# Reloading one image of each quad through GpSimd's queue in a group norm and depthwise convolution kernel

## Chip, cores and metric

The kernel runs on one core of a Trainium2 chip. The metric is the device time of one execution in microseconds (us). The kernel before takes 2180.22 us, the median of three executions (2179.28 to 2180.88).

## What is computed

x has 16 images of 256 channels and 128 x 128 points, in float32. Each image is group-normalised (32 groups of 8 channels), convolved channel by channel with a 5 x 5 kernel whose 16 nonzero taps come from 8 weights with both signs, and added to x:

```python
def _gn(v, G=32, eps=1e-5):
    g = v.reshape(B_, G, C_ // G, H_, W_)
    m = jnp.mean(g, axis=(2, 3, 4), keepdims=True)
    s = jnp.var(g, axis=(2, 3, 4), keepdims=True)
    return ((g - m) / jnp.sqrt(s + eps)).reshape(v.shape)

x = x + _L0_conv_ref(_gn(x), L0_conv_weight)   # depthwise, padding 2
```

## The kernel before

The unit of work is a quad: four images (b = 0 to 3) of one group of 8 channels, 128 rows on the partitions. There are T = 32 groups x 4 = 128 quads, t = 0 to 127, handled in that order. Of the loops over t, all engines but SyncE keep a hardware loop of some quads' length (`in_steps`), while SyncE's programme is written out. In `quads(t, j)` j is the quad's place in the unrolled body and stands for t wherever only t modulo something matters.

`xt` holds SLOTS = 5 quads of x. Quad t sits in slot t % 5, is read there for the statistics and the normalisation, gets the convolution added in place, and is stored from there; then quad t + 5 is loaded into the slot. One image of a quad is moved by four transfers of 128 KB, one for each quadrant of 32 partitions.

The engines work on different quads at a time:

- SyncE stores quad t when all eight adds of t are done (`store`, line 175: `sp.wait_ge(added, (t + 1) * CG)`) and reloads each image when its store has landed (`reload`, line 170: `sp.wait_ge(stored[b], (t + 1) * 16 * QR)`). It goes strictly in the order of lines 188 to 196: stores 0, 1, 2, reload 0, store 3, reloads 1, 2, 3. That is 32 transfers for a quad, 16 out and 16 in.
- ScalarE sums quad t + 3 (`sum_x`, line 345, the first to read a loaded image, with a wait on `loaded`), makes the squares of t + 2 and writes the normalised quad t + 1 into `u`.
- TensorE does two channels (a pair) at a time: each channel's banded matrices `bands` against `patches`, into the PSUM tiles `wide` and `crossed`. Before `crossed` of a pair it waits for `z_made` of the pair two before it (line 260).
- VectorE goes, for each pair, through `from_crossed` (line 500, PSUM to `z`, releases `z_made`), `from_wide` (line 491, PSUM to `z`) and `to_patches` (line 480). Once a quad five small operations of `scale_of` (line 465) stand before `from_wide` of pair 0. `z` holds ZR = 4 channels, two pairs, and so `from_wide` of pair n waits for the adds of pair n - 2.
- GpSimd adds `z` to `xt`, channel by channel (`add`, line 443), released by `z_made`. In quads with t % 4 = 3 it also makes the next group's band of channel c after add c (`band`, line 432).

The lines that order VectorE behind GpSimd, in `from_wide` with n = t * 4 + p:

```python
dve.wait_ge(wide_made, 2 * n + 2)
if not isinstance(t, int) or n >= 2:
    dve.wait_ge(added, 2 * n - 2)
```

Of the kernel before, what the change touches and what calls it, by code (L numbers as in the profile page):

```python
# [12 lines left out]
BLK = 32  # L13
QR = P // BLK
# [11 lines left out]
QUADS = 4  # L26
SLOTS = 5
# [9 lines left out]
QUADRANTS = (0, 2, 1, 3)  # L37
# [3 lines left out]
AHEAD = 3  # L41

CROSSED = 4

WIDES = 4
CROSSINGS = 2
# [2 lines left out]
def preact_conv(nc, x, taps, band_mask, out):  # L49
# [3 lines left out]
    T = G * QUADS  # L53
# [5 lines left out]
    IS = BLK + 2  # L59
    WIDE = NBLK - CROSSED  # L60
    REPS = -(-OUTW // PERIOD)
# [4 lines left out]
    x_q = x.rearrange("(k b) (g c) (i q) w -> g k b q i c w", b=QB, c=CG, q=QR)  # L66
    out_q = out.rearrange("(k b) (g c) (i q) w -> g k b q i c w", b=QB, c=CG, q=QR)

    with ExitStack() as ctx:
# [3 lines left out]
        def sem(name):  # L73
            return ctx.enter_context(nc.semaphore(name))
# [28 lines left out]
        var, mean_p, half_p, ratio_p = (stat[:, j, :] for j in range(4))  # L103

        loaded = [[sem(f"loaded{k}_{b}") for b in range(QB)] for k in range(SLOTS)]
        stored = [sem(f"stored{b}") for b in range(QB)]
        consts_in = sem("consts_in")
        ones_set = sem("ones_set")
# [26 lines left out]
        def image(j, b):  # L135

            return xt[:, j % SLOTS, :, b * PITCH:b * PITCH + W]
# [19 lines left out]
        def load(engine, t, b):  # L157
            for q in QUADRANTS:
                engine.dma_start(image(t, b)[q * BLK:(q + 1) * BLK], x_q[t // QUADS, t % QUADS, b, q])\  # L159
                    .then_inc(loaded[t % SLOTS][b], 16)  # L160
# [7 lines left out]
        @block.sync  # L168
        def _(sp):
            def reload(t, b):  # L170
                if t + SLOTS < T:
                    sp.wait_ge(stored[b], (t + 1) * 16 * QR)
                    load(sp, t + SLOTS, b)

            def store(t, b):
                sp.wait_ge(added, (t + 1) * CG)
                for q in QUADRANTS:
                    sp.dma_start(out_q[t // QUADS, t % QUADS, b, q], image(t, b)[q * BLK:(q + 1) * BLK])\
                        .then_inc(stored[b], 16)

            for t in range(SLOTS):
                if t == SLOTS - 1:
                    for q in range(QR):
                        sp.wait_ge(period_made[q], 2 * TURNS)
                for b in range(QB):
                    if t > 0 or b % 2 == 0:
                        load(sp, t, b)
            for t in range(T - 1):
                store(t, 0)
                store(t, 1)  # L190
                store(t, 2)
                reload(t, 0)
                store(t, 3)
                reload(t, 1)
                reload(t, 2)
                reload(t, 3)

            for half in range(2):
                sp.wait_ge(added, (T - 1) * CG + (half + 1) * CG // 2)
                for b in range(QB if half == 0 else QB // 2):  # L200
                    store_half(sp, b, half)
            for b in range(QB):
                sp.wait_ge(stored[b], (T + 1) * 16 * QR)

        @block.tensor
        def _(pe):
# [17 lines left out]
            def to_crossed(j, c, rows, shift, half, start=False, stop=False):  # L224

                at = c % 2 * CROSSED * BLK
                return nc.tensor.matmul(  # L227
                    crossed[halves[1 - half], (j * PAIRS + c // 2) % CROSSINGS, at:at + CROSSED * BLK],
                    weights(c, rows, shift, half), moving(j, c, rows, shift)[:, WIDE:NBLK],
# [113 lines left out]
        @block.scalar  # L343
        def _(act):
            def sum_x(t, j, b):
                act.wait_ge(loaded[j % SLOTS][b], ((t - j) // SLOTS + j // SLOTS + 1) * 16 * QR)
                if not isinstance(t, int) or t > 0:
                    act.wait_ge(totals_made, t + 1)
                if b > 0:
                    act.wait_ge(sum_made, t * QB + b)  # L350
                elif not isinstance(t, int) or t > 0:
                    act.wait_ge(square_made, t * QB)
                nc.scalar.activation(unused[:, :, :], image(j, b), ACT.Identity,  # L353
                                     accum_out=sums[:, 1, b:b + 1]).then_inc(sum_made, 1)

            def make_mean(t, j):
                act.wait_ge(totals_made, t + 1 if isinstance(t, int) and t == 0 else t + 2)
                nc.scalar.activation(minus_mean[:, j % SLOTS, :], totals[:, 1, :], ACT.Identity, scale=-1.0 / N_ALL)\
                    .then_inc(mean_made, 1)

            def squares(t, j, b):
                if b > 0:
                    act.wait_ge(square_made, t * QB + b)
                else:
                    act.wait_ge(mean_made, t + 1)
                    act.wait_ge(sum_made, t * QB + QB)
                nc.scalar.activation(unused[:, :, :], image(j, b), ACT.Square,  # L367
                                     bias=minus_mean[:, j % SLOTS, b:b + 1],
                                     accum_out=sums[:, 0, b:b + 1]).then_inc(square_made, 1)

            def take_root(t, j):
                act.wait_ge(totals_made, t + 2 if isinstance(t, int) and t == 0 else t + 3)
                if not isinstance(t, int) or t >= 1:
                    act.wait_ge(shift_made, t)
                nc.scalar.activation(var, totals[:, 0, :], ACT.Identity, bias=eps[:, :], scale=1.0 / N_ALL)\  # L375
                    .then_inc(root_made, 1)
                nc.scalar.activation(mean_p, minus_mean[:, j % SLOTS, :], ACT.Identity).then_inc(root_made, 1)
                nc.scalar.activation(root[:, :], totals[:, 0, :], ACT.Sqrt, bias=eps[:, :], scale=1.0 / N_ALL)\  # L378
                    .then_inc(root_made, 1)

            def normalize(t, j, b):
                act.wait_ge(shift_made, t + 1)
                if not isinstance(t, int) or t >= 2:
                    act.wait_ge(patches_made, (t - 1) * PAIRS)
                nc.scalar.activation(u_image(j % 2, b), image(j, b), ACT.Identity,  # L385
                                     scale=scale[:, b:b + 1], bias=shift[:, b:b + 1]).then_inc(u_made, 1)

            def after_event(t, j):
                left = T - 1 - t if isinstance(t, int) else T
                if left >= 1:  # L390
                    take_root(t + 1, j + 1)
                if left >= 2:
                    make_mean(t + 2, j + 2)
                    squares(t + 2, j + 2, 0)
                if left >= 1:
                    for b in range(QB):
                        normalize(t + 1, j + 1, b)
                if left >= 2:
                    for b in range(1, QB):
                        squares(t + 2, j + 2, b)  # L400
                if left >= 3:
                    for b in range(QB):
                        sum_x(t + 3, j + 3, b)

            for q in range(QR):
                act.dma_start(scratch[tap_rows[q]], taps[q]).then_inc(consts_in, 16)
            act.dma_start(mask[:, :], band_mask).then_inc(consts_in, 16)
            load(act, 0, 1)
            load(act, 0, 3)
            act.wait_ge(ones_set, 2)  # L410
            nc.scalar.activation(spare[:, :], ones[:, 0:1], ACT.Sqrt)
            for b in range(QB):
                sum_x(0, 0, b)
            make_mean(0, 0)
            for b in range(QB):
                squares(0, 0, b)
            take_root(0, 0)
            for b in range(QB):
                normalize(0, 0, b)
            make_mean(1, 1)  # L420
            for b in range(QB):
                squares(1, 1, b)
            in_steps(act, after_event, 5, 2 * SLOTS, 3)
            act.wait_ge(added, T * CG)
            for b in range(QB // 2, QB):
                store_half(act, b, 1)

        @block.gpsimd
        def _(pool):
# [13 lines left out]
            def add(t, j, c):  # L443

                pool.wait_ge(z_made, (t * PAIRS + c // 2) * 2 + 2)  # L445
                result = xt[:, j % SLOTS, c, :].rearrange("p (n w) -> p n w", w=OUTW)
                nc.gpsimd.tensor_tensor(result, result, z[:, c % ZR, :, 0:OUTW], ALU.add).then_inc(added, 1)  # L447

            def quads(t, j):
                for c in range(CG):  # L450
                    add(t, j, c)
                    if j % QUADS == QUADS - 1 and not (isinstance(t, int) and t == T - 1):
                        band(t + 1, (t - j) // QUADS + (j + 1) // QUADS, c)

# [157 lines left out]
```

## Time and profile before

| | |
|---|---|
| median of three executions | 2180.22 us |
| the profiled execution | 2172.82 us |
| its span, first to last instruction | 2170.2 us |
| quads | 128 |
| moved by DMA | 538.51 MB |
| transfers issued by SyncE | 4096 |
| by ScalarE | 21 |
| by GpSimd | 0 |

All numbers of the trace come from the one profiled execution. The times in it are counted from its first instruction. A busy share is an average over the whole span; what an engine waits for is in the list of waits and in the timeline, where a bracket behind an instruction gives the idle time before it and what ended it. A row of several instructions (xN) spans from the start of the first to the end of the last. SPq is SyncE's instruction queue: its rows are the issues of transfers, not the movement of their bytes. PEld is TensorE's loading of weights.

### The profile page before, as it was taken

How to read it: one execution, taken by the hardware profiler on the slowest of the kernel's cores; microseconds unless marked ns; L12 is line 12 of the kernel's file. 1: busy time of each engine (PE TensorE's matmuls, PEld its weight loads, DVE VectorE, ACT ScalarE, POOL GpSimd, SP SyncE). 2: the span in 40 equal slices, each digit the busy share in tenths (PEclk: the TensorE clock that was granted, in tenths of full speed). 3: DMA queues.
4: the chain of work that ended last, by engine and by line, in shares of the span. 5: the costliest groups of instructions: out<-in, count | busy, mean ns of one | idle time of the engine just before them, and what ended most of it. 6: DMA issues, size and time to landing. Idle time of an engine off the chain costs nothing.

```text
span 2170.2 us, 74278 instructions
## 1 busy us (share of the span) xinstructions
PE 2121.3 (98%) x25696; PEld 1556.6 (72%) x25696; DVE 1875.1 (86%) x2731; ACT 1865.0 (86%) x3058; POOL 1495.1 (69%) x1285
## 2 busy tenths in 40 slices
PE   6999999999999999999999999999999999999997
PEld 4677777777777777777777777777777777777775
DVE  6888888888888888888888888888888888888886
ACT  5888888888888888888888888888888888889882
POOL 1667777677776677776777766777767777767775
PEclk9999999999999999999999999999999999999999
DMA  9799999999999999999999999999999999999996
GB/s 198 183 252 251 254 254 253 254 255 252 255 252 260 256 251 259 254 253 252 258 255 252 259 253 254 254 254 252 254 257 254 254 251 257 255 253 253 257 239 156
DMA packets 1114708, 538.51 MB, mean 248 GB/s; under 512 B 65968, under 2 KB 1114544, under 8 KB 1114576
## 3 DMA queue, kind: packets, MB, share of 16 engines
q1 hardware_dynamic: 1111040, 535.56, 99.1%
q10 hardware_dynamic: 3536, 1.79, 0.4%
q14 instruction: 122, 1.00, 0.1%
q8 instruction: 10, 0.16, 0.0%
HBM read 268.65 MB, written 268.44 MB: 247 GB/s over the span
## 4 chain that ended last, share of the span: by engine, by line
PE 72%; POOL 14%; issue 10%; ACT 1%; DVE 1%; DMA 1%; POOLq 0%; ACTq 0%; DVEq 0%
PE wide L220 53%; PE crossed L227 17%; POOL xt L447 12%; PE totals L284 2%; POOL bands L441 2%; DMA xt<-x_dram 1%; ACT u L385 0%; ACT unused L367 0%; POOLq L445 0%; DVE z L506 0%; PE wide L324 0%; DVE patches L489 0%; ACT unused L353 0%; ACTq L159 0%; DVE sums L538 0%
## 5 line engine op out<-in xcount | busy, mean ns | idle before, releaser
L220 PE MATMUL wide<-patches,bands 64*64 64x480 f32 x12288 | 1938.3, 572 | 4.4 <-DVE patches L489 2.8
L447 POOL TENSOR_TENSOR xt<-xt,z 128x532 f32<-128x532 f32 x1024 | 1337.6, 1323 | 639.9 <-DVE z L506 639.2
L220 PEld LDWEIGHTS wide<-patches,bands 64*64 64x64 f32 x12288 | 989.2, 132 | 229.2 <-issue 7.7
L227 PE MATMUL crossed<-patches,bands 64*64 64x128 f32 x12288 | 1005.6, 273 | 14.4 <-DVE z L506 1.7
L227 PEld LDWEIGHTS crossed<-patches,bands 64*64 64x64 f32 x12288 | 766.5, 132 | 310.0 <-issue 260.0
L497 DVE STREAM_TRANSPOSE z<-wide 128x960 f32<-128x960 f32 x512 | 605.7, 1183 | 200.7 <-PE wide L220 187.2
L489 DVE STREAM_TRANSPOSE patches<-u 128x1216 f32<-128x1216 f32 x512 | 718.4, 1403 | 1.3 <-ACT u L385 1.2
L367 ACT ACTIVATE unused<-xt,minus_mean 128x1024 f32<-128x1024 f32 x512 | 589.1, 1151 | 22.1
L385 ACT ACTIVATE u<-xt,shift,scale 128x1024 f32<-128x1024 f32 x512 | 594.2, 1233 | 4.4 <-DVE shift L478 3.8
L353 ACT ACTIVATE unused<-xt 128x1024 f32<-128x1024 f32 x504 | 535.4, 1062 | 23.8 <-DMA xt<-x_dram 6.3
L506 DVE STREAM_TRANSPOSE z<-crossed 64x256 f32<-64x256 f32 x1024 | 458.5, 448 | 38.9 <-PE crossed L227 2.7
L375 ACT ACTIVATE stat<-totals,eps 128x4 f32<-128x4 f32 x128 | 30.5, 238 | 211.4 <-PE totals L284 211.4
L441 POOL TENSOR_TENSOR bands<-mask,periods 128x240 f32<-128x240 f32 x256 | 174.4, 682 | 26.7 <-DVE periods L548 26.7
L284 PEld LDWEIGHTS totals<-sums,ones 64*64 64x64 f32 x1040 | 83.9, 133 | 49.1 <-issue 41.2
L284 PE MATMUL totals<-sums,ones 64*64 64x8 f32 (+1 forms) x1040 | 96.0, 196 | 8.6 <-DVE sums L538 6.4
L367 ACT ACTIVATION_READ_ACCUMULATOR unused<-xt,minus_mean 128x1 f32 x512 | 95.7, 187 | 0.0
L353 ACT ACTIVATION_READ_ACCUMULATOR unused<-xt 128x1 f32 x504 | 94.1, 187 | 0.0
L378 ACT ACTIVATE root<-totals,eps 128x4 f32<-128x4 f32 x128 | 32.6, 255 | 0.0
L468 DVE RECIPROCAL inverse<-root 128x4 f32<-128x4 f32 x128 | 22.8, 178 | 9.6 <-ACT root L378 5.8
L470 DVE SCALAR_TENSOR_TENSOR stat<-stat,inverse 128x4 f32<-128x4 f32 x128 | 21.8, 170 | 4.4
L473 DVE TENSOR_TENSOR stat<-stat,inverse 128x4 f32<-128x4 f32 x128 | 21.8, 170 | 4.4
L548 DVE COPY periods<-wide 128x512 f32<-128x512 f32 x20 | 12.4, 684 | 14.3 <-PE wide L324 14.3
(21 smaller groups left out, 126.3 us busy)
## 6 DMA issues: line engine op xcount, KB each, us to landing
xt<-x_dram SPq DMA_DIRECT2D x2040, 128.0 KB, 3.2
out_dram<-xt SPq DMA_DIRECT2D x2032, 128.0 KB, 2.7
out_dram<-xt SPq DMA_DIRECT2D x24, 64.0 KB, 1.9
xt<-x_dram ACTq DMA_DIRECT2D x8, 128.0 KB, 9.2
out_dram<-xt ACTq DMA_DIRECT2D x8, 64.0 KB, 2.1
xt<-taps_dram ACTq DMA_DIRECT2D x4, 48.0 KB
mask<-band_mask_dram ACTq DMA_DIRECT2D x1, 15.0 KB
```

The costliest lines, as they stand in the source:

```text
L220: return nc.tensor.matmul(wide[halves[half], (j * CG + c) % WIDES, 0:WIDE * BLK], weights(c, rows, shift, half), moving(j, c, rows, shift) ...
L227: return nc.tensor.matmul(crossed[halves[1 - half], (j * PAIRS + c // 2) % CROSSINGS, at:at + CROSSED * BLK], weights(c, rows, shift, half ...
L284: mm = nc.tensor.matmul(totals[halves[half], what, :], ones[rows, 0:HP], sums[rows, what, :], start=rows == lower, stop=rows == upper)
L353: nc.scalar.activation(unused[:, :, :], image(j, b), ACT.Identity, accum_out=sums[:, 1, b:b + 1]).then_inc(sum_made, 1)
L367: nc.scalar.activation(unused[:, :, :], image(j, b), ACT.Square, bias=minus_mean[:, j % SLOTS, b:b + 1], accum_out=sums[:, 0, b:b + 1]).th ...
L378: nc.scalar.activation(root[:, :], totals[:, 0, :], ACT.Sqrt, bias=eps[:, :], scale=1.0 / N_ALL)\
L385: nc.scalar.activation(u_image(j % 2, b), image(j, b), ACT.Identity, scale=scale[:, b:b + 1], bias=shift[:, b:b + 1]).then_inc(u_made, 1)
L441: nc.gpsimd.tensor_tensor(made, where, weights, ALU.mult).then_inc(band_made, 1)
L447: nc.gpsimd.tensor_tensor(result, result, z[:, c % ZR, :, 0:OUTW], ALU.add).then_inc(added, 1)
L489: nc.vector.transpose(patches[:, (j * PAIRS + p) % RING, :, 1:1 + BLK], src).then_inc(patches_made, 1)
L497: nc.vector.transpose(z[:, at:at + 2, 0:WIDE, :], wide[:, 2 * p % WIDES:2 * p % WIDES + 2, 0:WIDE * BLK])\
L506: nc.vector.transpose(z[to, at:at + 2, WIDE:NBLK, :], made).then_inc(z_made, 1)
```

## The change

SyncE no longer reloads image 0. For quads t - 1 = 0 to 122, GpSimd issues the four transfers that load image 0 of quad t + 4, one behind each of adds 2, 3, 4 and 5 of quad t. Ahead of the first it waits until the four stores of image 0 of quad t - 1 have landed. In a quad with t % 4 = 3 the transfer stands between the add and the band of the same channel. ScalarE's `sum_x` of an image 0 waits on the new semaphore from quad 5 on. Everything else is as before.

```diff
@@ SyncE @@
                 store(t, 0)
                 store(t, 1)
                 store(t, 2)
-                reload(t, 0)
                 store(t, 3)
                 reload(t, 1)
                 reload(t, 2)
@@ ScalarE, sum_x @@
-                act.wait_ge(loaded[j % SLOTS][b], ((t - j) // SLOTS + j // SLOTS + 1) * 16 * QR)
+                again = (t - j) // SLOTS + j // SLOTS
+                if b == 0 and not (isinstance(t, int) and t < SLOTS):
+                    act.wait_ge(first_reloaded[j % SLOTS], again * 16 * QR)
+                else:
+                    act.wait_ge(loaded[j % SLOTS][b], (again + 1) * 16 * QR)
@@ GpSimd, with FIRST_RELOAD = 2 @@
+            def reload_first(t, j, i):
+
+                if i == 0:
+                    pool.wait_ge(stored[0], (t + 1) * 16 * QR)
+                q = QUADRANTS[i]
+                g = (t - j) // QUADS + (j + SLOTS) // QUADS
+                pool.dma_start(image(j, 0)[q * BLK:(q + 1) * BLK], x_q[g, (j + SLOTS) % QUADS, 0, q])\
+                    .then_inc(first_reloaded[j % SLOTS], 16)
+
             def quads(t, j):
                 for c in range(CG):
                     add(t, j, c)
+                    if 0 <= c - FIRST_RELOAD < QR and not (isinstance(t, int) and not 0 < t <= T - SLOTS):
+                        reload_first(t - 1, j - 1, c - FIRST_RELOAD)
                     if j % QUADS == QUADS - 1 and not (isinstance(t, int) and t == T - 1):
                         band(t + 1, (t - j) // QUADS + (j + 1) // QUADS, c)
```

## Rows read from the trace of the kernel before

**Rows 1.** The page: busy us, share of the span and instructions of each engine.
```profile
PE 2121.3 (98%) x25696; PEld 1556.6 (72%) x25696; DVE 1875.1 (86%) x2731; ACT 1865.0 (86%) x3058; POOL 1495.1 (69%) x1285
```
**Rows 2.** Waits over the span: engine and line, released by: us, times, longest.
```profile
POOL xt L447 <- DVE z L506: 639.2, 447, 16.9
PEld crossed L227 <- issue: 260.0, 396, 1.1
...
ACT unused L353 <- DMA xt<-x_dram: 6.3, 2, 3.6
```
**Rows 3.** Timeline of VectorE: start us, length us, instruction, idle before it.
```profile
1008.94 0.93 DVE L506 STREAM_TRANSPOSE z<-crossed 64x256 f32<-64x256 f32 x2
1010.06 1.18 DVE L497 STREAM_TRANSPOSE z<-wide 128x960 f32<-128x960 f32 x1 [0.19 <-PE wide L220]
...
1018.08 1.18 DVE L497 STREAM_TRANSPOSE z<-wide 128x960 f32<-128x960 f32 x1 [0.24 <-PE wide L220]
...
1022.90 1.18 DVE L497 STREAM_TRANSPOSE z<-wide 128x960 f32<-128x960 f32 x1 [0.34 <-PE wide L220]
...
1026.56 1.18 DVE L497 STREAM_TRANSPOSE z<-wide 128x960 f32<-128x960 f32 x1 [0.19 <-PE wide L220]
...
1034.51 1.18 DVE L497 STREAM_TRANSPOSE z<-wide 128x960 f32<-128x960 f32 x1 [0.25 <-PE wide L220]
...
1039.44 1.18 DVE L497 STREAM_TRANSPOSE z<-wide 128x960 f32<-128x960 f32 x1 [0.46 <-PE wide L220]
...
1043.10 1.18 DVE L497 STREAM_TRANSPOSE z<-wide 128x960 f32<-128x960 f32 x1 [0.19 <-PE wide L220]
```
**Rows 4.** Timeline of TensorE's weight loads at 1010 us.
```profile
1009.99 0.19 PEld L227 LDWEIGHTS crossed<-patches,bands 64*64 64x64 f32 x2 [0.88 <-issue]
```
**Rows 5.** Timeline of SyncE's issues.
```profile
1011.58 6.26 SPq L178 DMA_DIRECT2D out_dram<-xt  x12
1017.88 2.00 SPq L159 DMA_DIRECT2D xt<-x_dram  x4
...
1021.94 6.14 SPq L159 DMA_DIRECT2D xt<-x_dram  x12
1028.12 6.21 SPq L178 DMA_DIRECT2D out_dram<-xt  x12
```
**Rows 6.** Timeline of GpSimd: pairs 1 to 3 of quad 58, then quad 59.
```profile
1013.67 2.59 POOL L447 TENSOR_TENSOR xt<-xt,z 128x532 f32<-128x532 f32 x2 [1.11 <-DVE z L506]
...
1021.63 2.61 POOL L447 TENSOR_TENSOR xt<-xt,z 128x532 f32<-128x532 f32 x2 [1.11 <-DVE z L506]
...
1029.66 0.67 POOL L441 TENSOR_TENSOR bands<-mask,periods 128x240 f32<-128x240 f32 x1
1030.29 1.32 POOL L447 TENSOR_TENSOR xt<-xt,z 128x532 f32<-128x532 f32 x1
...
1032.21 1.32 POOL L447 TENSOR_TENSOR xt<-xt,z 128x532 f32<-128x532 f32 x1
```
**Rows 7.** DMA issues by kind: count, KB each, median us from issue to landing.
```profile
xt<-x_dram SPq DMA_DIRECT2D x2040, 128.0 KB, 3.2
out_dram<-xt SPq DMA_DIRECT2D x2032, 128.0 KB, 2.7
```
**Rows 8.** Timeline of ScalarE: the sums of quad 62, first and last of four.
```profile
1031.05 1.06 ACT L353 ACTIVATE unused<-xt 128x1024 f32<-128x1024 f32 x1
...
1034.60 1.07 ACT L353 ACTIVATE unused<-xt 128x1024 f32<-128x1024 f32 x1
```
**Rows 9.** Source line 447: the adds' least, median and greatest duration in ns.
```profile
L447 POOL TENSOR_TENSOR xt<-xt,z x1024: 1302/1322/1350, 51.2 to 2160.9; 128x532 f32<-128x532 f32 x171
```
**Rows 10.** Windows: length, busy us of PE, PEld, DVE, ACT, POOL, clock, DMA share, GB/s.
```profile
0.00:50.00 50.00, 29.47 (x198) 19.92 (x200) 30.96 (x58) 25.54 (x44) 7.11 (x13) 1.00 1.19 205
...
1024.00:1040.00 16.00, 15.87 (x196) 11.66 (x192) 13.91 (x22) 14.14 (x24) 13.63 (x15) 1.00 1.04 257
...
2150.00:2170.00 20.00, 7.84 (x101) 5.71 (x91) 5.89 (x9) 0.00 (x0) 9.86 (x8) 0.78 0.80 202
```

More of the change, by code:

```diff
@@ L43 @@
 CROSSED = 4
+FIRST_RELOAD = 2
 WIDES = 4
@@ L105, in preact_conv @@
         loaded = [[sem(f"loaded{k}_{b}") for b in range(QB)] for k in range(SLOTS)]
+        first_reloaded = [sem(f"first_reloaded{k}") for k in range(SLOTS)]
         stored = [sem(f"stored{b}") for b in range(QB)]
```

## The prediction

> **What bounds the kernel now.** Start with the profile page's engine table [rows 1]: of a span of 2170.2 us TensorE shows busy for 98%, at a granted clock of 1.00 in the steady part [rows 10], VectorE and ScalarE for 86%, GpSimd for 69%. Nothing is obviously free, so the question is who waits for whom. The list of waits [rows 2] shows that GpSimd waits for VectorE's `z` transposes (639 us in all), and that TensorE's weight loads for `crossed` sit still 396 times for 260 us. ScalarE, the only reader of a reloaded image, waits for a load twice, for 6.3 us. So no load sets the pace.
>
> The timeline of two quads shows the loop that does. I call a quad with t % 4 = 3 a band quad, because GpSimd also makes eight bands for the next channel group in it; quad 58 is a plain one and quad 59 a band quad. VectorE goes `from_crossed`, `from_wide`, `to_patches` [rows 3]. A `from_crossed` ends at 1009.87 and the `crossed` weights start at 1009.99 after 0.88 us of idleness [rows 3, 4]; the next `from_wide` starts 0.19 us after VectorE would have been free, when TensorE's `wide` is done. The two engines hold each other, and whatever starts a `from_wide` later moves that loop as a whole. From `from_wide` to the corresponding one a quad later it is 16.50 us (1010.06 to 1026.56) or 16.54 us (1022.90 to 1039.44).
>
> GpSimd is beside that loop, with slack. `from_wide` of a pair needs the adds of the pair two before it (line 495), as `z` holds two pairs. That slack is the first thing to read, and the second is SyncE: its transfers stand without a gap, 32 in 16.54 us (1011.58 to 1028.12), or 0.517 us each [rows 5]. The last add of quad 58 ends at 1024.24 [rows 6] and its stores start at 1028.12, so SyncE runs 3.9 us behind. That backlog costs nothing yet: the loads of quad 62, issued from 1017.88 to 1028.08, land 3.2 us later [rows 7], at 1031.3, and ScalarE reads the four images from 1031.05 to 1034.60 on [rows 8]; the last image has some 3 us left, the first (landed by about 1023) some 8.
>
> **The change, part by part.** *SyncE* loses 4 of 32 issues: 4 x 0.517 = 2.07 us a quad, leaving 28 x 0.517 = 14.5 us of work in a quad of 16.5 us. The backlog of 3.9 us is gone within two or three quads, and stores then start at the last add. Worth to the end: nothing, since only loads wait behind SyncE and the loads were in time.
>
> *The new wait* on GpSimd comes after add 2 of the next quad, for the store of image 0. Queued behind it are all later adds and bands; VectorE waits for those. With the backlog, the store of image 0 of quad 58 would be issued by 1028.12 + 4 x 0.517 and land 2.7 us after its last issue began [rows 7], at about 1032.4, against an add 2 that ends at 1031.61 [rows 6]: GpSimd would stand 0.8 us. Without it everything is 3.9 us earlier, landed at 1028.5, 3 us before add 2 ends. I cost it at nothing; its cover is SyncE's idle 2 us a quad.
>
> *The loads of image 0* are issued behind adds 2 to 5, so from about 1031.6 instead of some 6.2 us after 1028.12 for quad 63; even if GpSimd spreads them over 7 us they land near 1042, and image 0 of quad 63 is read a quad after 1031.05, at 1047.6. Bytes are the same. No loss, no gain.
>
> *GpSimd's four issues* are what costs. Call one d. No row shows a transfer issued by GpSimd. The nearest below is SyncE's issue of the same 128 KB, 0.517 us [rows 5]. On GpSimd itself the rows are the band product, 240 elements in 0.68 us, and the add, 532 elements in 1.32 us [rows 6]. One transfer is 32 partitions x 8 channels = 256 rows of 512 bytes; going once through 256 is about the band product's work, going through them for the source and for the destination about the add's. This likeness is a guess. I take the middle, d = 1.0 us, with 0.52 and 1.32 as the near ends; below nothing is excluded, an instruction that hands out a transfer removes no GpSimd work, and above the add I can't exclude anything. That it costs GpSimd's own time, in order with the adds, is assumed.
>
> The Trainium skill (SBUF — State Buffer, section A bandwidth-pool intuition that's wrong) says that the descriptors of a DMA issued from GpSimd are written by GpSimd's own cores, and gives about 620 ns for such a DMA alone, 3100 ns for one that meets a VectorE copy holding the port that the two engines share. No row here shows such a DMA; by 0.62 the sum below would be 31 x (4 x 0.62 - 1.89) = 18 us. The trace speaks against the second figure here, if that lock is what would cause it: the adds, which use GpSimd's port, take 1302 to 1350 ns whatever VectorE does beside them [rows 9].
>
> Now the deadlines. Plain quad 58 [rows 3, 6]: a second add starts 1.28 us after the first. Pair 1 starts at 1013.67; its add 3 now ends at 1013.67 + 1.28 + d + 1.32 = 1016.27 + d, needed at 1018.08, so d may be 1.81. Pair 2 starts at 1013.67 + 2 x (1.28 + d) = 1016.23 + 2d, or with its `z` if that is later, and ends at 1018.83 + 3d, needed at 1022.90: 1.36. Pair 3 ends at 1021.39 + 4d, needed at 1026.56: 1.29. With d = 1.0 all hold: a plain quad costs nothing.
>
> Band quad 59 [rows 3, 6]: add and band alternate almost without a gap, pair 0's last band ends at 1030.33. Add 3 ended at 1033.53, now 1033.53 + d, needed at 1034.51: 0.98. Add and band together take 1.92 us from one add's start to the next (1030.29 to 1032.21), so add 4 starts at 1032.21 + 1.92 + 2d = 1034.13 + 2d, and add 5 ends at 1034.13 + 1.92 + 1.32 + 3d = 1037.37 + 3d, needed at 1039.44: 0.69. Add 6 starts at 1037.97 + 4d, and add 7 ends at 1037.97 + 1.92 + 1.32 + 4d = 1041.21 + 4d, needed at 1043.10: 0.47. As GpSimd is never idle in this stretch, what is lost is the largest lateness, 4d - 1.89 us: 2.11 us at d = 1.0. Transfers stand in quads 1 to 123, band quads among them are 3, 7, ... 123, so 31; 31 x 2.11 = 65 us. After pair 3 the next quad has its own pair 0 free of transfers, so nothing carries over.
>
> **Rivals.** (1) *Hidden.* If d is under 0.47 us the band quads hold too, and the time stays at 2180. For it: SyncE does such a transfer in 0.517 us, and 0.517 costs only 31 x 0.18 = 6 us. Against: on GpSimd 240 elements take 0.68. (2) *Every quad.* If d is above 1.29 the plain quads pay as well, 4d - 5.17 each, 92 of them. At 1.32 it is 31 x 3.39 + 92 x 0.11 = 115 us (2295); at 1.5 it is 127 + 76 = 203 us (2383). (3) *The wait bites.* If SyncE doesn't catch up, because its issues stretch beside a second queue (the DMA engines show busy all the time, 1.04, in quad 59 [rows 10]), GpSimd stands 0.8 us behind add 2 in a band quad even with a small d: with d at 0.47, 31 x 0.8 = 25 us, 2205. It decides from issues of 16.5 / 28 = 0.59 us on. (4) *Faster.* SyncE's 16.54 us a round and the loop's 16.5 are the same number; if transfers do set the pace in a way that the waits don't show, 2 us a quad come off SyncE and the next bound is TensorE's busy time, 2121 of 2170 us. Of these 49 us idle, 33 lie in the first 50 and the last 20 us [rows 10], so up to 16 us could come back, 2164. Against: ScalarE's 6.3 us, and 3 us of margin on the latest image.
>
> **How the numbers follow.** The profiled execution took 2172.8 us, 2.6 us around its span, and the median is 2180.2, 0.34% above; the loss is a sum of microseconds and goes on the median: 2180 + 65 = 2245. Chances: d between 0.5 and 1.3, slower through the band quads alone, 0.55; above 1.3, 0.18; hidden, 0.14; the wait bites, 0.05; faster, 0.08. A measurement of this kernel tells 0.2% (4.4 us) from no change. Slower 0.55 + 0.18 + 0.05 = 0.78, same 0.14, faster 0.08. The range goes from 2178 (hidden, so that case is in) to 2390 (d = 1.5); left out are faster, 0.08, and half of the case above 1.3, a little under 0.1.
>
> **What would show it.** In the profile after: GpSimd's DMA instructions between the adds, and d as the extra distance between add 2 and add 3 of a plain quad. Plain quads still 16.5 us apart, band quads some 2 us longer, with `from_wide` waiting for GpSimd at the next quad's pairs 0 and 1. SyncE waiting for the last add about 2 us a quad. ScalarE still not waiting for a load. I am wrong if the quads keep their 16.5 us although d is above 0.5, if plain quads lengthen with d near 1, or if GpSimd is held by the store's semaphore.

## Result: a little slower, a seventh of what was forecast

The changed kernel takes 2190.15 us, the kernel before in the same comparison 2180.55 us. The ratio is 1.0046 (95% interval 1.0033 to 1.0059), 9.6 us or 0.46% slower. Forecast were 2245 us; the sign was right, the size was not. The difference is clear of noise, but small.

The page of the kernel after, its engine table, the two large DMA queues and GpSimd's transfers (line, count, busy us, mean ns, idle before):

```profile
span 2187.9 us, 75372 instructions
...
PE 2127.9 (97%) x25696; PEld 1542.8 (71%) x25696; DVE 1878.3 (86%) x2731; ACT 1873.8 (86%) x3058; POOL 1769.5 (81%) x1777
...
q1 hardware_dynamic: 977216, 471.04, 92.1%
q0 software_dynamic: 23616, 64.52, 12.3%
...
L461 POOL DMA_DIRECT2D xt<-x_dram x492 | 291.2, 592 | 45.1 <-DMA out_dram<-xt 25.2
```

Against [rows 1] GpSimd has gone from 69% to 81%, by 492 transfers of 0.59 us. That is d: forecast at 1.0, below the band product's 0.68 and above SyncE's 0.517. Its waits in the same kernel, with those of VectorE and ScalarE that matter here (waiting engine, tile and line, what ended the wait, us in all, count, longest in us):

```profile
ACT stat L381 <- issue: 28.0, 9, 3.8
...
DVE z L514 <- POOL xt L453: 39.2, 57, 1.4
...
POOL xt L461 <- DMA out_dram<-xt: 25.2, 25, 1.5
POOL xt L461 <- issue: 19.5, 25, 2.2
...
ACT unused L359 <- DMA xt<-x_dram: 5.8, 2, 3.4
```

And from the waits of SyncE's DMA queue in the same kernel:

```profile
SPq L181 <- POOL xt L453: 258.1, 144, 17.7
```

The same wait in the kernel before:

```profile
SPq L178 <- POOL xt L447: 68.9, 99, 15.8
```

SyncE now waits for the adds 258 us in all, 2.0 us a quad as forecast, though 69 us of it (most of it the first waits) were there before. But GpSimd does wait for the store: 25.2 us have it as releaser, and of the other 19.5 at this line, which have none, 6.7 are left in a kernel without that wait (no_store_wait, below). And ScalarE stands 28 us at `stat`, nine times, with no releaser, 3.1 us each. Neither was in the sum.

A band quad of after, quad 59: GpSimd's timeline in the kernel after (start, duration, engine and line, operation, in brackets the idle time before and what ended it):

```profile
1042.24 0.70 POOL L447 TENSOR_TENSOR bands<-mask,periods 128x240 f32<-128x240 f32 x1
1042.88 1.33 POOL L453 TENSOR_TENSOR xt<-xt,z 128x532 f32<-128x532 f32 x1
1044.15 0.61 POOL L461 DMA_DIRECT2D xt<-x_dram  x1
1044.76 0.69 POOL L447 TENSOR_TENSOR bands<-mask,periods 128x240 f32<-128x240 f32 x1
1045.40 1.33 POOL L453 TENSOR_TENSOR xt<-xt,z 128x532 f32<-128x532 f32 x1
...
1049.83 1.31 POOL L453 TENSOR_TENSOR xt<-xt,z 128x532 f32<-128x532 f32 x1
```

VectorE's timeline of the same stretch, `from_wide` of pairs 0, 1 and 2 of quad 60:

```profile
1047.00 1.18 DVE L514 STREAM_TRANSPOSE z<-wide 128x960 f32<-128x960 f32 x1 [0.46 <-PE wide L222]
...
1051.18 1.18 DVE L514 STREAM_TRANSPOSE z<-wide 128x960 f32<-128x960 f32 x1 [0.71 <-POOL xt L453]
...
1054.97 1.18 DVE L514 STREAM_TRANSPOSE z<-wide 128x960 f32<-128x960 f32 x1 [0.32 <-PE wide L222]
```

From add to add it is 2.52 us (1042.88 to 1045.40) against 1.92 in [rows 6], so a transfer costs GpSimd 0.60 us here. The last add ends at 1051.14 and pair 1's `from_wide` starts at 1051.18, 4.18 us behind pair 0's where [rows 3] has 3.66 (1039.44 to 1043.10): 0.52 us late. The forecast's formula gives 4 x 0.60 - 1.89 = 0.51. So the place and the formula are right. But pair 2's `from_wide` starts at 1054.97, 7.97 us behind pair 0's, with no lateness in it.

Over all quads I took the start-to-start time of pair 1's `from_wide` from one quad to the next, medians by the quad it leads into, in us. "Scattered" is what single quads 8 to 119 have above their median (by over 0.12 us), summed. Each row is one traced execution.

| kernel (GpSimd time added) | t % 4 = 0 | 1 | 2 | 3 | four quads | scattered |
|---|---|---|---|---|---|---|
| before, first trace | 16.55 | 16.49 | 16.55 | 16.50 | 66.09 | 1.4 |
| before, second trace | 16.55 | 16.50 | 16.55 | 16.50 | 66.09 | 12.6 |
| after (0.60) | 17.07 | 15.99 | 16.71 | 16.50 | 66.27 | 14.0 |
| work06 (0.50) | 16.72 | 16.34 | 16.55 | 16.50 | 66.11 | 11.5 |
| work10 (0.80) | 17.91 | 15.99 | 16.71 | 16.50 | 67.11 | 0.6 |
| work15 (1.51) | 20.73 | 17.34 | 17.34 | 17.34 | 72.75 | 0.0 |
| shift3 (0.60) | 17.05 | 16.00 | 16.71 | 16.50 | 66.25 | 11.1 |
| shift4 (0.60) | 16.67 | 16.38 | 16.55 | 16.50 | 66.10 | 7.1 |

In after the 0.52 us of a band quad is given back in the next one but for 0.18 us in four quads: 31 x 0.18 = 5.6 us. The other 4 us of the result, and the scattered column, are what the experiments are about.

### The profile page after: what moved, and what is told of

Its sections match the earlier page's. It is cut to its first block, busy times and chain, and to the rows that moved or that the text cites. A ratio compares the mean times of both kernels' runs of the same rounds, so it can differ in the third digit from the quotient of the medians.

```text
span 2187.9 us, 75372 instructions
## 1 busy us (share of the span) xinstructions
PE 2127.9 (97%) x25696; PEld 1542.8 (71%) x25696; DVE 1878.3 (86%) x2731; ACT 1873.8 (86%) x3058; POOL 1769.5 (81%) x1777
## 3 DMA queue, kind: packets, MB, share of 16 engines
q1 hardware_dynamic: 977216, 471.04, 92.1%
q0 software_dynamic: 23616, 64.52, 12.3%
q14 instruction: 125, 1.02, 0.2%
## 4 chain that ended last, share of the span: by engine, by line
PE 30%; POOL 29%; issue 21%; SPq 8%; DMA 4%; DVE 4%; POOLq 1%; ACT 1%; ACTq 0%; DVEq 0%
PE wide L222 22%; POOL xt L453 21%; PE crossed L229 7%; SPq L181 5%; POOL xt L461 5%; POOL bands L447 4%; DMA out_dram<-xt 4%; SPq L162 3%; DVE patches L506 1%; DVE z L523 1%; PE totals L286 1%; POOLq L461 1%; DMA xt<-x_dram 1%; ACT u L391 0%; ACT unused L373 0%
## 5 line engine op out<-in xcount | busy, mean ns | idle before, releaser
L229 PE MATMUL crossed<-patches,bands 64*64 64x128 f32 x12288 | 982.8, 273 | 22.0 <-DVE z L523 13.3
L229 PEld LDWEIGHTS crossed<-patches,bands 64*64 64x64 f32 x12288 | 744.0, 132 | 326.4 <-issue 276.9
L391 ACT ACTIVATE u<-xt,shift,scale 128x1024 f32<-128x1024 f32 x512 | 596.2, 1237 | 15.8 <-DVE shift L495 14.7
L461 POOL DMA_DIRECT2D xt<-x_dram x492 | 291.2, 592 | 45.1 <-DMA out_dram<-xt 25.2
L286 PEld LDWEIGHTS totals<-sums,ones 64*64 64x64 f32 x1040 | 78.4, 133 | 51.9 <-issue 38.5
```

The costliest lines, as they stand in the source:

```text
L229: return nc.tensor.matmul(crossed[halves[1 - half], (j * PAIRS + c // 2) % CROSSINGS, at:at + CROSSED * BLK], weights(c, rows, shift, half ...
L286: mm = nc.tensor.matmul(totals[halves[half], what, :], ones[rows, 0:HP], sums[rows, what, :], start=rows == lower, stop=rows == upper)
L461: pool.dma_start(image(j, 0)[q * BLK:(q + 1) * BLK], x_q[g, (j + SLOTS) % QUADS, 0, q])\
```

## Experiments

**A second trace of the kernel before, and GpSimd time without transfers.** The rest of the change is taken away: SyncE reloads as before, and GpSimd gets plain work of a chosen size at the places of the transfers.

```diff
+            def fill(t, i):
+                ...
+                some = ones[:, 0:110].unsqueeze(1).broadcast_to([P, 2, 110])
+                nc.gpsimd.tensor_tensor(filler[:, :, :], some, some, ALU.add).then_inc(filled, 1)
...
                     add(t, j, c)
+                    if 0 <= c - 2 < QR and not (isinstance(t, int) and not 0 < t <= T - SLOTS):
+                        fill(t - 1, c - 2)
```

> The kernel before, unchanged, for a second trace of it. The first trace took 2172.8 us where its unprofiled runs took 2180. If that gap is chance in ScalarE's loop ends (every ten quads its first instruction waits with nothing to release it), a second trace should show between 2172 and 2182 us, with the quads that run over their 16.5 us among 15, 25, ... 115. Ratio to before 1.000, within 0.001.

> The kernel before, with a GpSimd operation of the transfer's length (220 elements, about 0.60 us) behind adds 2 to 5 of quads 1 to 123, and no transfer moved and no wait for a store. Theory (the band quads pay for GpSimd's time): from_wide of pair 1 after each band quad comes 0.5 us late, of which 0.16 to 0.17 us stays, 31 x 0.17 = 5 us; median 2185 to 2186, ratio 1.0025. The formula of the prediction, all lateness stays: 31 x (4 x 0.60 - 1.89) = 16 us, 2196. Rival (GpSimd's time costs nothing, the wait for the store or the second queue costs all): 2180, ratio 1.000.

> As the run with 0.60 us, but 404 elements, about 1.0 us each: the value on which the prediction rested. Formula of the prediction: lateness 4 x 1.0 - 1.89 = 2.11 us in each of 31 band quads, 65 us, 2245. Theory that about 0.35 us of the lateness is taken up by the slack of the other chain of pairs: 31 x 1.75 = 54 us, 2235. Rival (GpSimd's time costs nothing): 2180.

> The kernel before with 824 elements of GpSimd work behind adds 2 to 5 of quads 1 to 123; by the steps read so far (0.515 us at 220 elements, 0.815 at 404) about 1.50 us each. It tests the deadlines of plain quads, which open at 1.29. Formula of the prediction: 31 x (4 x 1.5 - 1.89) + 92 x (4 x 1.5 - 5.17) = 127 + 76 = 203 us, 2384. With 0.36 us taken up after each late quad and some 10 us of scattered stalls that vanish in a slower kernel: 31 x 3.75 + 92 x 0.47 - 10 = 149 us, 2330.

Measured: before again 2180.9 us, ratio 0.9999; its traced execution took 2184.8 us, the slowest of its eleven, as the first trace was faster than its median. work06 2181.1 us, 0.9992 (0.9983 to 1.0001): nothing. The work came out at 0.50 us and not 0.60, and the rival that GpSimd's time is free had forecast 2180 too, so by its time this run doesn't decide. work10 2203.6 us, 1.0102 (1.0086 to 1.0117), 22 us: GpSimd's time is not free, but at 0.80 us instead of 1.0 it is also far below both other forecasts. work15 2377.7 us, 1.0897 (1.0880 to 1.0914), some 195 us; the forecast's formula (203 us) came nearer than the theory with 0.36 us taken up (149 us).

GpSimd's row of the added work in work06 (line, operation, count, busy us, mean ns, idle before):

```profile
L455 POOL TENSOR_TENSOR filler<-ones 128x220 f32<-128x220 f32 x492 | 273.6, 556 | 0.0
```

The same row in work10:

```profile
L455 POOL TENSOR_TENSOR filler<-ones 128x404 f32<-128x404 f32 x492 | 424.3, 862 | 0.0
```

VectorE's timeline in work10, `from_wide` of pairs 0 and 1 of quad 60, behind a band quad:

```profile
1053.38 1.18 DVE L508 STREAM_TRANSPOSE z<-wide 128x960 f32<-128x960 f32 x1 [0.83 <-POOL xt L449]
...
1058.02 1.18 DVE L508 STREAM_TRANSPOSE z<-wide 128x960 f32<-128x960 f32 x1 [1.17 <-POOL xt L449]
```

Read as extra distance between adds, they are 0.50 and 0.80 us, and the formula gives a lateness of 0.11 and 1.31 us. The table has 0.17 and 1.36. (At 0.80 us pair 0 waits for the adds as well, 0.83 us where it idles 0.46 in [rows 3]; its deadline of 0.69 gives 3 x 0.80 - 2.07 = 0.33.) For 1.51 us it gives 129 us in band quads and 92 x (4 x 1.51 - 5.17) = 80 in plain ones, 209 against 195. In the table the band quad's lateness is 4.18 us against 4.15, and a plain quad is 0.84 us longer against 0.87. The deadlines hold at all three sizes. What doesn't hold is that all lateness stays: of 0.17 us 0.02 stays in four quads, of 0.52 0.18, of 1.36 1.02. Some 0.35 us is taken up each time, as long as GpSimd isn't late in every quad. In the kernel after, behind a band quad, pair 1 is 0.53 us later than in the kernel before, pair 2 not at all, pair 3 0.46, and pair 0 of the quad behind 0.20 (medians). My reading, from the program's order and not from a run of its own: `from_wide` of pairs 0 and 2 and of pairs 1 and 3 are released by different rounds through TensorE (`z_made` of pair n lets the `crossed` of pair n + 2 start), and the late round can be the one that has slack.

By the table work10 should cost 31 x 1.02 = 32 us, and it costs 22. The scattered column says where the 10 us went: an execution of the kernel before can have 12.6 us of them, the slower kernel has 0.6. Here are waits of the second trace of the kernel before:

```profile
ACT unused L353 <- DMA xt<-x_dram: 40.6, 64, 3.8
...
ACT stat L375 <- issue: 13.1, 6, 2.3
```

The first trace had 6.3 us, twice, for the first line [rows 2], the first loads, and nothing for the second. In the second trace SyncE's backlog grew from some 4 to 7.5 us, until image 3 landed at the moment when it was read, from about quad 45 on. Work06 shows the same (61 waits for loads), and so do the kernel before with ScalarE written out (28) and without its bands (41). So the kernel before *can* be held up by its loads, and in four traces out of five of such kernels, with SyncE's full list and a loop of 16.5 us a quad, it was. The first one, at 2172.8 us, was 7.4 us under its own median, and it wasn't held up. That this is the whole 7.4 us is not shown: of the 12.6 us scattered in the second trace 8.8 stand in quads where ScalarE's loop of ten quads ends (below), against 1.4 in the first.

**Which part of the change costs: the wait, the bands, the second queue.** In no_store_wait the transfers go to a tile of their own and wait for no store, so image 0 is not reloaded. after_no_bands drops the `band` call from `quads`, so the bands stay those of the first group. In small_transfers the kernel before gets four extra transfers of 16 KB a quad on GpSimd's queue, in quads 1 to 123.

```diff
-                if i == 0:
-                    pool.wait_ge(stored[0], (t + 1) * 16 * QR)
+                if i == 0 and (not isinstance(t, int) or t > 0):
+                    pool.wait_ge(elsewhere_in, t * 16 * QR)
```

> The kernel after, but GpSimd's four transfers go to a tile of their own, so they wait for no store; image 0 of each quad's slot isn't reloaded after quad 4, so these images are wrong in the output. Number, size and place of the transfers are as in the kernel after. Theory (GpSimd's wait for the store costs some 4 to 5 us of the 9.6, in the few band quads where it bites): 2185 to 2186, as the run with GpSimd work of 0.60 us. Rival (the wait costs nothing, issue time and the second queue are all): 2190.

> The kernel after without the band products for channel groups 1 to 31 (their convolution is wrong in the output; TensorE does the same work with the first group's bands). No quad is a band quad any more. Theory (5 to 6 us of the loss are lateness behind band quads, the rest is GpSimd's wait for the store): regular quads all 16.50 or 16.55 us, no from_wide 0.5 us late after quads 4k + 3; with the wait's share of 3 to 4 us left, 2183 to 2185, ratio 1.001 to 1.0015. Rival (the second queue itself disturbs, whatever GpSimd's slack): 2190, ratio 1.004.

> The kernel before, with SyncE's reloads as they were, and in addition four transfers of 16 KB (32 partitions x 512 bytes) from GpSimd behind adds 2 to 5 of quads 1 to 123, into a tile that nobody reads and without a wait for a store. Theory (a transfer's presence on GpSimd's queue makes ScalarE's loop ends dearer, not its bytes): ratio 1.002 to 1.003, ScalarE's waits without a releaser 20 us or more in all. Rival (the bytes in large packets do it): ratio 1.000, such waits 13 us or less. GpSimd's time for a transfer of 32 rows instead of 256 is read beside it: if it stays near 0.58 us, its cost doesn't go by rows.

Measured: no_store_wait 2187.3 us, 1.0027 (1.0016 to 1.0038); after_no_bands 2185.5 us, 1.0035 (1.0022 to 1.0049), more than the theory allowed; small_transfers 2221.1 us, 1.0178 (1.0164 to 1.0192), which nobody expected. Its row of transfers:

```profile
L456 POOL DMA_DIRECT2D elsewhere<-x_dram x492 | 256.6, 522 | 7.3 <-issue 7.3
```

And from its waits, ScalarE's for loads:

```profile
ACT unused L355 <- DMA xt<-x_dram: 92.3, 129, 3.6
```

8 MB more traffic, 1.5%, in 492 more transfers, and the kernel becomes bound by its loads: ScalarE waits for one 129 times, in 103 of the quads. SyncE's 32 issues are a round as long as the compute loop: 0.517 us from one issue to the next in the first trace of before, 0.521 in the second, 0.529 here, which is 16.9 us a round, and four quads take 67.3 us instead of 66.1. So what stretches the issues shows. Whether the bytes or the mere number of transfers beside SyncE's stretch them, no run separates; 0.50 us of GpSimd work at the same places (work06) doesn't. This is the opposite of "only loads wait behind SyncE and the loads were in time". (A transfer of 32 rows costs GpSimd 0.52 us and one of 256 rows 0.59, so its price goes hardly by rows: my likeness to passes over elements was wrong.)

In after_no_bands ScalarE's wait without a releaser had grown to 35.5 us, ten times, although its lateness behind band quads was gone. All scattered excess of that trace, 14.7 us, stands in quads 15, 25, ... 115 and the quad behind: there ScalarE's loop of ten quads ends. In the kernel after it is 10.3 of 14.0 us. One of them in ScalarE's timeline of the kernel after:

```profile
1296.48 0.24 ACT L381 ACTIVATE stat<-totals,eps 128x4 f32<-128x4 f32 x1 [3.23 <-issue]
```

VectorE's timeline at the same place:

```profile
1297.03 0.18 DVE L485 RECIPROCAL inverse<-root 128x4 f32<-128x4 f32 x1 [1.47 <-ACT root L384]
```

In an ordinary quad ScalarE idles some 1.5 us before this instruction, released by TensorE; here 3.23, and VectorE then waits 1.47 us for the root.

The traces also tell what comes with it. At each of the eleven loop ends (quads 15 to 115), in each of the six traces below, a packet of 8 KB of the instruction queue (q14 of the page) starts within ScalarE's idle time:

| trace | idle at a loop end, mean us | of it before the packet starts | after that |
|---|---|---|---|
| before, first | 2.16 | 0.28 | 1.88 |
| before, second | 2.19 | 0.45 | 1.74 |
| no_image0 | 2.49 | 0.53 | 1.96 |
| shift4 | 2.54 | 0.61 | 1.92 |
| after | 2.98 | 1.07 | 1.91 |
| after_no_bands | 3.43 | 1.35 | 2.08 |

In the other quads such a packet falls in this idle time in 3 to 7 of 98. From the packet's start ScalarE goes on after about 1.9 us everywhere, and what differs most is when the packet starts. So the wait without a releaser is most likely one for instructions. It also stands in the first trace of before, where the list of waits puts it down to TensorE. Why the packet starts later in some kernels no run shows.

**ScalarE's loop written out, and SyncE's relief alone.** no_image0 is the kernel before without `reload(t, 0)` and with nobody else doing it.

```diff
-            in_steps(act, after_event, 5, 2 * SLOTS, 3)
+            for t in range(T):
+                after_event(t, t)
```

> The kernel before without any reload of image 0 from quad 5 on, neither by SyncE nor by GpSimd: the SyncE half of the change alone, and one eighth of the steady traffic less (these images are wrong in the output). Theory (the scattered stalls of the kernel before, 12.4 us in its second trace, come from engines that wait for instructions while the DMA engines are full): the stalls go, 2169 to 2172, ratio 0.995. Rival (they are loop ends of ScalarE and have nothing to do with traffic; SyncE's issue time is hidden): 2181, ratio 1.000.

> The kernel before with ScalarE's quads written out instead of a loop of ten quads; all its work in the same order. Of the 12.4 us of scattered stalls in the second trace of before, 8.7 us stand in quads 15, 25, ... 115 and the quad behind each, where ScalarE's loop ends. Theory (the loop end costs them): these go, 2171 to 2173, ratio 0.996. Rival (fetching instructions from full DMA engines costs, loop or not): a written-out programme has more to fetch, 2181 or more.

> The kernel after with ScalarE's quads written out. Theory (loop ends of ScalarE stall both kernels alike, some 8 to 10 us): 2180 to 2182, still 5 to 9 us above the kernel before when that is written out in the same way. Rival (the change made the loop ends dearer, and that is its cost): the two written-out kernels within 2 us of each other.

> The kernel before without any reload of image 0 from quad 5 on (stale in the output) and with ScalarE's quads written out: SyncE's relief alone, bands kept, nothing on GpSimd's queue. Theory (SyncE's relief is worth some 10 us once ScalarE's loop ends are gone): 2171 to 2173, ratio 0.995 to 0.996. Rival (the 0.5% came from the missing bands): 2176 to 2179, ratio 0.998 to 1.000.

> The kernel before without the band products for groups 1 to 31 (wrong output) and with ScalarE's quads written out; SyncE as busy as in before. Theory (SyncE's relief gives the 0.5%): 2177 to 2180, ratio 0.999 to 1.000. Rival (the missing bands give it): 2172, ratio 0.995.

> The kernel after without the band products for groups 1 to 31 (wrong output from there on) and with ScalarE's quads written out. Theory (the change costs in two places only, the quads behind band quads and ScalarE's loop ends, which the second queue makes dearer): both are gone, so 2177 to 2180, ratio 0.999 to 1.000, as the kernel before when written out (0.9997). Rival (something else of the change costs as well, the wait for the store or the traffic of the second queue): above 2182, ratio over 1.001.

> The kernel after with GpSimd's transfers going to a tile of their own and waiting for no store (image 0 stale from quad 5 on, wrong in the output), and ScalarE's quads written out. Theory (the lateness behind band quads leaves 0.17 us in 31 places, 5 us, less what scattered stalls give back): 2181, ratio 1.0013, the same as the kernel after when written out, since the wait for the store falls in plain quads, which have slack. Rival (the wait costs 3 us): 2178, ratio 1.000.

| kernel | ratio, ScalarE in a loop | ratio, written out |
|---|---|---|
| before | 1 | 0.9997 (0.9988 to 1.0006) |
| no_image0 (SyncE's relief alone) | 0.9987 (0.9978 to 0.9996) | 0.9962 (0.9949 to 0.9974) |
| before_no_bands | | 0.9987 (0.9977 to 0.9996) |
| after | 1.0046 (1.0033 to 1.0059) | 1.0013 (1.0004 to 1.0022) |
| shift4 (below) | 0.9984 (0.9975 to 0.9992) | 0.9975 (0.9966 to 0.9984) |
| no_store_wait | 1.0027 (1.0016 to 1.0038) | 0.9982 (0.9973 to 0.9991) |
| after_no_bands | 1.0035 (1.0022 to 1.0049) | 0.9952 (0.9938 to 0.9966) |

Writing ScalarE out gives the kernel before nothing that can be told, the kernels with the transfers behind adds 2 to 5 0.3 to 0.8%, and shift4, which has the same transfers behind adds 4 to 7, only 0.09%, within its noise. So the rival is right that the loop ends are dearer with the change as it was made, but they go by where the transfers stand. And no_image0, without any transfer from GpSimd, gains 0.25% too, so this isn't the second queue alone; when loads no longer hold the kernel up, the loop ends seem to be what is next. (A written-out programme doesn't fetch more: the instruction queue moved 0.81 MB in the kernel after against 1.02 with the loop.) Three runs came out as neither of their forecasts had it: before_unrolled (no gain at all), no_image0 (0.13% instead of 0.5 or nothing), and after_no_bands_unrolled, faster than both.

SyncE's relief is worth something: 0.35% between the two written-out kernels, 0.13% beside the loop ends. In no_image0_unrolled, which has the relief and no loop, ScalarE's waits for loads are those of the first loads only, and `stat` waits for TensorE's `totals` in all 128 quads:

```profile
ACT stat L377 <- PE totals L283: 179.1, 128, 6.2
...
ACT unused L355 <- DMA xt<-x_dram: 5.9, 2, 3.5
```

and no quad of that trace exceeds its median. (Its traffic is one eighth less. But after_no_bands_unrolled has the full traffic and 0.9952, 0.45% under before_unrolled, of which the missing bands are 0.10, by before_no_bands_unrolled. The 0.35% that is left is the same, so the traffic is hardly what gives it.) The wait for the store costs 0.31% between the two written-out kernels (1.0013 and 0.9982), where the theory had put it at nothing, since it falls in plain quads.

**Where the wait comes from.** SyncE's queue in the kernel after, the stores of quad 56:

```profile
999.68 9.35 SPq L181 DMA_DIRECT2D out_dram<-xt  x16
```

GpSimd's timeline behind add 2 of quad 57:

```profile
1004.62 1.33 POOL L453 TENSOR_TENSOR xt<-xt,z 128x532 f32<-128x532 f32 x1 [1.05 <-DVE z L523]
1007.26 0.58 POOL L461 DMA_DIRECT2D xt<-x_dram  x1 [1.32 <-DMA out_dram<-xt]
```

The stores start at 999.68 and GpSimd goes on at 1007.26. The forecast had 2.7 us from the last issue to landing. SyncE's backlog is gone, but when the stores start, nine of its 12 reloads of the quad before and the last of GpSimd's four are still moving in the same 16 DMA engines (the last lands at 1005.25), whose busy share is 1.20, 1.25 and 1.15 in the three windows of 3 us from 998 to 1007 (over 1, as packets overlap). Image 0's store lands 6.3 us after its first issue behind quads with t % 4 = 0 and 1, 6.0 with 2 and 4.0 with 3 (medians), against 4.3 in the forecast and 4.6 to 5.0 in the kernel before. In no_image0, where nobody reloads image 0, it lands after 3.9 us in all of them: so the forecast would have held for SyncE's relief alone, and what it missed is what GpSimd's four loads do to the landing. After a band quad the next but one is the tight one (t % 4 = 1, 29 of GpSimd's 45 us), as its adds run early while SyncE is late: it starts the stores of the quad before 0.84 us behind the last add, and those of the others 0.03.

**Moving the transfers.** shift3 and shift4 are the whole kernel after with `FIRST_RELOAD` at 3 and 4. shift4 also lets ScalarE sum image 0 last, since it lands later, and after_sum_last has that alone.

```diff
-FIRST_RELOAD = 2
+FIRST_RELOAD = 4
...
-                    for b in range(QB):
-                        sum_x(t + 3, j + 3, b)
+                    for place, b in enumerate((1, 2, 3, 0)):
+                        sum_x(t + 3, j + 3, b, place)
```

> The same with ScalarE's loop of ten quads. If lateness behind band quads (3 parts in a thousand) and the wait for the store (2 to 3) are gone from the change's 1.0046 and ScalarE's loop ends stay dearer: ratio 0.999 to 1.000, 2178 to 2181. Rival (as above): 2190.

> The whole kernel after, ScalarE's quads written out, the four transfers behind adds 4 to 7 instead of 2 to 5, and ScalarE summing image 0 last, as it now lands later. By the deadlines: the store has landed 3 us before add 4 ends; in a band quad pair 2 has one transfer before its second add (allowed 1.88 us) and pair 3 ends at 1041.21 + 3d, needed at 1043.10, so d may be 0.63 against 0.605. Neither cost is left: 2172 to 2175, ratio 0.996, faster than both kernels. Rival (the costs don't sit in those two places): 2181, as the kernel after written out (1.0013).

> The kernel after with the transfers behind adds 3 to 6, ScalarE as in the kernel after. The store of image 0 lands at the latest 0.8 us after add 2 ends, and add 3 ends 1.3 us after it: no wait left. In a band quad pair 3 still ends at 1041.21 + 4d, 0.5 us late. Theory (the wait cost 0.2 to 0.3%, the lateness as much): ratio 1.001 to 1.002, 2182 to 2185. Rival (the wait was free): 1.0045, 2190; rival (the lateness was free): 0.998, 2176.

> The kernel after, with ScalarE summing image 0 of each quad last instead of first, nothing else. Theory (no load was late, so the order costs and gives nothing; the gain of the transfers behind adds 4 to 7 is their place): 2188 to 2191, ratio 1.004 to 1.005. Rival (the order is the gain): 2177, ratio 0.998.

Measured: after_sum_last 1.0049 (1.0032 to 1.0065), shift3 2184.3 us, 1.0020 (1.0009 to 1.0031), shift4 2176.8 us, 0.9984 (0.9975 to 0.9992), shift4_unrolled 2174.0 us, 0.9975 (0.9966 to 0.9984). The order of the sums is nothing; moving by one add takes the wait away (4.0 us of idleness at the transfers in its trace, from 45.1), 0.26%, and leaves the lateness (the table's 17.05); moving by two takes the lateness too, 0.36% more. Not all of that is lateness: between the two traces four quads lose 0.15 us, 4.7 us in all, and what stands in the quads of loop ends falls from 11.1 to 5.5 us. The waits of ScalarE and GpSimd in shift4:

```profile
ACT stat L381 <- issue: 11.6, 4, 3.0
...
ACT unused L359 <- DMA xt<-x_dram: 6.2, 2, 3.8
POOL xt L461 <- issue: 5.1, 10, 0.6
```

Its row of transfers:

```profile
L461 POOL DMA_DIRECT2D xt<-x_dram x492 | 290.4, 590 | 5.1 <-issue 5.1
```

And VectorE's timeline, a `from_wide` of pair 1 behind a band quad:

```profile
1046.31 1.18 DVE L514 STREAM_TRANSPOSE z<-wide 128x960 f32<-128x960 f32 x1 [0.29 <-POOL xt L453]
```

No transfer waits for a store any more, each costs the same 0.59 us, and pair 1 is 0.1 us late (0.29 of idleness where it has 0.19). The same transfers with the same reliefs and prices are faster than the kernel before by 0.16%, and by 0.25% with ScalarE written out.

## Why the prediction was wrong, point by point

*Where GpSimd's time is paid* held: band quads alone pay, at pair 1 of the next quad, by 4d - 1.89 us; four sizes agree within 0.1 us (and the plain quads' deadline within 7% of the sum).

*The size of d* is the step that failed by most, a mis-sized term: 0.60 us, not 1.0. In the formula that alone takes 65 us to 31 x 0.51 = 16. The rows gave only 0.52 and 1.32 as ends, and as the sum is flat to 0.47 and steep behind, the middle was no safe value. The figure of the Trainium skill (SBUF — State Buffer, section A bandwidth-pool intuition that's wrong) of about 620 ns for such a DMA alone was nearer than the middle of my rows: the trace has 584 to 747 ns. The 3100 ns beside a VectorE copy appear nowhere in it; VectorE's long operations here are transposes, so that case may simply not occur.

*"What is lost is the largest lateness"* failed: about 0.35 us of it is taken up, so 0.52 costs 0.18, 5.6 us.

*"I cost the wait at nothing"* failed. The backlog went as forecast, but the landing time was taken from a row with one queue: 4.3 us from first issue to landing, where 6.3 came. It costs 0.26%, 5.7 us. I had this as a rival, by a different road (issues that stretch, in band quads); the wait falls mostly two quads behind them.

*"Worth to the end: nothing"* for SyncE's relief failed, and with it the reading of the bound. The relief is worth 0.13%, or 0.35% when ScalarE's loop ends are away. The rows for it were in front of me: 16.54 us for SyncE's round against 16.50 to 16.54 for the loop, and a profiled execution 0.34% under the median of its own kernel. I carried that 7.4 us over as an offset, when it was a sign that the traced execution lacked waits that others have, those for loads among them. The mechanism stood in the rival "faster", at 0.08 and with up to 16 us.

*ScalarE's loop ends* were in no step. Writing them out is worth 0.33% in the kernel after (1.0046 to 1.0013), nothing that can be told in before.

That the sign came out right is in part luck: of the 9.6 us the lateness that I had forecast is some 5.6. The rest is a wait and dearer loop ends, which I had at nothing, less a relief that I had at nothing too.

The parts don't add up simply, as each hides another: in the kernel after they are + 0.26 (wait) + 0.36 (lateness, with a part of the loop ends), and what is left is shift4's - 0.16, relief less the loop ends that remain; together + 0.46%.

## What to carry to other kernels

When a profiled execution is faster than the median of its kernel by more than the effects at stake, its list of waits isn't that of an ordinary run: look for two rounds of equal length, as the one that loses is not in the trace. When work moves to another engine, write down a deadline for each place where it could stand; here two adds' distance is worth 0.6% and turns a small loss into a smaller gain. And cost a wait by the landing time with the new queue's traffic in it, not with the old one's.

## What the runs showed that I had not expected

A transfer from GpSimd takes its queue 0.59 us for 256 rows of 512 bytes and 0.52 us for 32 rows. Its packets are larger than SyncE's for the same rows, 2.7 KB in the mean (64.52 MB in 23,616) against 0.48 KB (471.04 MB in 977,216). A program written out for 128 quads on ScalarE was never slower than its loop of ten, and a loop end can leave the engine idle for 3 to 4 us where 1.5 are usual, with a packet of the instruction queue in each such gap. And 492 transfers more, with 1.5% more traffic, cost 1.8% of the time.
